# Joint output by pairs of groups on column halves with context loads begun in the phase before, and the vision output product with its weights standing

## The diff under test

Joint output: two groups (a pair, 8 sequences) are projected together, group 0 of a pair into partitions 0 to 63 and group 1 into 64 to 127. Everything behind it works on pairs: 8 rounds in place of 16. The RMS norm's square sum is worked out from the layer norm's sum of squares, so that the second square and the second reduction go. The context buffers are now four pairs deep and live from the phase before; three pairs are loaded from that phase's last pass on, ahead of its last stores, and the fourth pair right behind these.

Vision: the weights stand and the attended values move, four matmuls of 512 columns to a half of the images, the two column halves of the array in turn. The result comes out turned, so ScalarE copies it to SBUF and four transposes turn it back. Both halves' products come ahead of both turn-backs. The two fillers between them are gone.

```diff
 class JointOutWeights:
-    KT, LOADS = 4, 1
+    KT, LOADS, AHEAD = 4, 1, 4
...
+    def load_ctx(self, sp, landed, q):
+        for c in range(2):
+            for b in range(GB):
+                image = GB * (2 * q + c) + b
+                sp.dma_start(self.cx[q % self.AHEAD][:, c, b].rearrange("p k t -> p (k t)"),
+                             self.dram["ctx_d"][image:image + 1].rearrange("b (p n) -> p (b n)", p=128)).then_inc(landed[q % self.AHEAD], 16)
...
 # vision, tensor
         def attend(f, i):
-            if f:
-                fill(pe, m, 1, 2)
             pe.wait_ge(act_s.sem, act_s.at(f"u{f}1", i))
-            for g in range(G):
-                for k in F2:
-                    mm = pe.matmul(ps[:, 4 * f, g * C:(g + 1) * C], mixed[f][:, k, g].rearrange("c j r -> c (j r)"), wvo[:, i, k, :], start=k == 0, stop=k == 1)
+            for k in F2:
+                for q in F2:
+                    mm = pe.matmul(ps[C * q:C * q + C, 4 * f, :], wvo[:, i, k, :], mixed[f][:, k, 4 * q:4 * q + 4].rearrange("c g j r -> c (g j r)"),
+                                   start=k == 0, stop=k == 1)
+            mm.then_inc(pe_s.mark(f"wide{f}"), 1)
+        def turn_back(f, i):
+            pe.wait_ge(act_s.sem, act_s.at(f"wide{f}", i))
+            for g in range(4):
+                mm = pe.transpose(ps[:, 4 * f + 1, g * 128:(g + 1) * 128], aT[f][:, g * 128:(g + 1) * 128], m.ident[:])
             mm.then_inc(pe_s.mark(f"attended{f}"), 1)
...
-            attend(0, i)
-            attend(1, i)
+            for f in F2:
+                attend(f, i)
+            for f in F2:
+                turn_back(f, i)
...
 # vision, scalar
+        def copy_wide(f, i):
+            act.wait_ge(pe_s.sem, pe_s.at(f"wide{f}", i))
+            act.activation(aT[f][:], ps[:, 4 * f, :], ACT.Copy).then_inc(act_s.mark(f"wide{f}"), 1)
...
 # joint attention, sync: behind the last pass's loads
+        for s in range(NBP):
+            sp.wait_ge(stored[s].sem, stored[s].at(AHEAD * PAIR // NBP - 1))
+        for k in range(AHEAD - 1):
+            m.joint_out_weights.load_ctx(sp, m.ctx_landed, k)
         for s in range(NBP):
             store(s, NP - 1, dve_v.at(f"ctx{last_unit[s]}", NP - 1))
+        m.joint_out_weights.load_ctx(sp, m.ctx_landed, AHEAD - 1)
...
 # joint output, sync
+        for q in range(NQ):
+            if q + AHEAD < NQ:
+                sp.wait_ge(pe_o.sem, pe_o.at(f"out{q}"))
+                W.load_ctx(sp, cl, q + AHEAD)
+            if q >= 2:
+                store(q - 2)
...
 # joint output, tensor
             for half in range(2):
                 for k in range(KT):
-                    mm = pe.matmul(ps[0:C, 2 * s + half, 0:2 * T], woT[:, k, :], cx[s][:, 2 * half:2 * half + 2, k, :], start=k == 0, stop=k == KT - 1)
+                    for c in range(2):
+                        mm = pe.matmul(ps[C * c:C * c + C, 2 * s + half, 0:2 * T], woT[:, k, :], cx[slot][:, c, 2 * half:2 * half + 2, k, :],
+                                       start=k == 0, stop=k == KT - 1)
...
             for j in range(GJ):
-                mm = pe.transpose(ps[0:TM, 4 + s, j * C:(j + 1) * C], oT[s][:, j * TM:(j + 1) * TM], m.ident[0:C, 0:C])
+                mm = pe.transpose(ps[0:TM, TURNED + j // 4, j % 4 * 2 * C:(j % 4 + 1) * 2 * C], oT[q % 2][:, j * TM:(j + 1) * TM], m.ident[:])
...
 # joint output, vector: normal(q), in place of a second square and reduction
+            dve.tensor_tensor(part[:, at], ss[:, at], rstd[:, at], ALU.mult).then_inc(S.mark(f"part{q}"), 1)
+            dve.wait_ge(S.sem, S.at(f"part{q}"))
+            dve.tensor_tensor(power[:, at], part[:, at], rstd[:, at], ALU.mult).then_inc(S.mark(f"power{q}"), 1)
...
-        for g in range(NG + 1):
-            if g < NG:
-                centre(g)
-            if g:
-                square_sum(g - 1)
-            if g < NG:
-                variance(g)
-            if g:
-                scale(g - 1)
-            if g < NG:
-                normal(g)
+        for q in range(NQ + 1):
+            if q < NQ:
+                centre(q)
+            if q:
+                scale(q - 1)
+            if q < NQ:
+                variance(q)
+                normal(q)
```

More of the change, by code:

```diff
@@ L275, in __init__ @@
         self.wo = stack.enter_context(nc.sbuf_tensor("po_wo", [C, 128, self.KT], F32, side="right"))
+        self.cx = [stack.enter_context(nc.sbuf_tensor(f"po_cx{s}", [128, 2, GB, self.KT, T], F32, side="right")) for s in range(self.AHEAD)]
         self.landed = landed
+    def load_ctx(self, sp, landed, q):
[4 more added lines that the diff above has]
+                             self.dram["ctx_d"][image:image + 1].rearrange("b (p n) -> p (b n)", p=128)).then_inc(landed[q % self.AHEAD], 16)
     def load(self, sp):
@@ L666, in vit_phase @@
     mixed = two("v_mixed", [2 * C, H // 2, G, 4, R])
+    aT = two("v_attended_t", [2 * C, 4 * 128])
     gl = two("v_gelu", [MLP, G * 4, R])
@@ L671, in vit_phase @@
     both = lambda *names: [f"{n}{f}" for n in names for f in F2]
-    pe_s = Steps(nc, m.whole, "vit_pe", ["h_turned0", "t_proj0", "h_turned1", "scores0", "t_proj1", "scores1"] + [f"mixed{x}" for x in fq] + both("attended")
+    pe_s = Steps(nc, m.whole, "vit_pe", ["h_turned0", "t_proj0", "h_turned1", "scores0", "t_proj1", "scores1"] + [f"mixed{x}" for x in fq] + both("wide", "attended")
                  + ["f_turned0", "mlp10", "f_turned1", "mlp20", "mlp11", "mlp21"])
-    act_s = Steps(nc, m.whole, "vit_act", ["ha0", "hb0", "t0", "ha1", "hb1"] + both("exp") + [f"u{x}" for x in fq]
+    act_s = Steps(nc, m.whole, "vit_act", ["ha0", "hb0", "t0", "ha1", "hb1"] + both("exp") + [f"u{x}" for x in fq] + both("wide")
                   + ["std_f0", "hf0", "std_f1", "gelu0", "hf1", "gelu1"])
@@ L769, in turn_mlp @@
         def turn_mlp(f, i):
-            fill(pe, m, 4 * f + 1, 4)
+            fill(pe, m, 4 * f, 4)
             pe.wait_ge(dve_s.sem, dve_s.at(f"ln{f}_xh", i))
@@ L862, in scalar @@
                     copy_mixed(f, q, i)
+            for f in F2:
+                copy_wide(f, i)
             deviation_mlp(0, i)
@@ L898, in add_bias, with add_rows @@
             dve.tensor_tensor(X4[f], X4[f], rows[:, i].unsqueeze(1).broadcast_to([128, G, C]), ALU.add).then_inc(S.mark(f"{step}{f}"), 1)
-        def add_rows(step, bias, f, bank, i):
-            flat = X4[f].rearrange("p g c -> p (g c)")
+        def add_rows(step, bias, f, added, i):
             dve.wait_ge(S.sem, S.at(f"{bias}{f}", i))
-            dve.tensor_tensor(flat, ps[:, bank, :], flat, ALU.add).then_inc(S.mark(f"{step}{f}"), 1)
+            x = X4[f] if len(added.shape) == 3 else X4[f].rearrange("p (q g) c -> p q g c", q=2)
+            dve.tensor_tensor(x, added, x, ALU.add).then_inc(S.mark(f"{step}{f}"), 1)
             dve.wait_ge(S.sem, S.at(f"{step}{f}", i))
@@ L944, in vector @@
                 dve.wait_ge(pe_s.sem, pe_s.at(f"attended{f}", i))
-                add_rows("x_attn", "x_bo", f, 4 * f, i)
+                turned = ps[:, 4 * f + 1, :].rearrange("p (g q c) -> p q g c", g=4, q=2)
+                add_rows("x_attn", "x_bo", f, turned, i)
                 norm(dve, S, f, i, act_s.sem, act_s.at(f"std_f{f}", i), 1)
@@ L949, in vector @@
                 dve.wait_ge(pe_s.sem, pe_s.at(f"mlp2{f}", i))
-                add_rows("x_mlp", "x_b2_", f, 4 * f + 2, i)
+                add_rows("x_mlp", "x_b2_", f, ps[:, 4 * f + 2, :].rearrange("p (g c) -> p g c", c=C), i)
                 norm(dve, dve_a, f, i + 1, act_a.sem, act_a.at(f"std{f}", i + 1), 2)
@@ L2068, in joint_out_phase @@
     J, KT = NB * T // TM, 4
+    NQ, PJ = NB // (2 * GB), 2 * GJ
     sb = lambda n, s, d=F32: st.enter_context(nc.sbuf_tensor(n, s, d))
[L2070 to L2074, removed]
@@ L2075, in joint_out_phase @@
-    zt = [sb(f"po_z{s}", [TM, GJ, C]) for s in range(2)]
-    zT = [sb(f"po_zt{s}", [C, GT]) for s in range(2)]
+    W = m.joint_out_weights
+    wo, wl, woT = W.wo, W.landed, sb("po_wot", [128, KT, C])
+    cx, cl, AHEAD = W.cx, m.ctx_landed, W.AHEAD
+    oT = [sb(f"po_ot{s}", [2 * C, GT]) for s in range(2)]
+    sq = [sb(f"po_sq{s}", [TM, PJ, C]) for s in range(2)]
+    mean, ss, std, rstd, part, power = (sb(f"po_{n}", [TM, J]) for n in ("mean", "ss", "std", "rstd", "part", "power"))
+    eps, eps_rms = sb("po_eps", [128, 1]), sb("po_eps_rms", [128, 1])
@@ L2077, in joint_out_phase @@
+    zt = [sb(f"po_z{s}", [TM, GJ, 2, C]) for s in range(2)]
+    zT = [sb(f"po_zt{s}", [2 * C, GT]) for s in range(2)]
     ps = m.psum
-    Z = 6
+    TURNED, Z = 4, 6
     S1 = lambda n, steps: Steps(nc, m.whole, n, steps)
-    cl = [m.whole.enter_context(nc.semaphore(f"po_ctx_landed{s}")) for s in range(2)]
     stored = [m.whole.enter_context(nc.semaphore(f"po_z_stored{s}")) for s in range(2)]
-    over = lambda name: [f"{name}{k}" for k in range(NG)]
-    pe_w, dve_w = S1("po_pe_w", ["wot"]), S1("po_dve_w", ["eps", "wot"])
@@ L2084, in joint_out_phase @@
```

(206 more changed lines are left out.)

12 lines of the change are left out of this document (1 added, 11 removed).

## The computation

```python
# vision, per layer i (Bsz = 64, 17 tokens, DIM = 64)
o = jnp.einsum('bhqk,bhkd->bhqd', a, v)
o = o.transpose(0, 2, 1, 3).reshape(Bsz, -1, HEADS * DH)
x = x + o @ Wo[i] + bo[i]
h = _ln(x, ff_ln_g[i], ff_ln_b[i])
x = x + jax.nn.gelu(h @ W1[i] + b1[i], approximate=False) @ W2[i] + b2[i]
...
# joint attention on h of 64 x 145 x 64
ctx = ctx.transpose(0, 2, 1, 3).reshape(b, H * KD, s)      # 512 x 145 per sequence
out = jnp.einsum('bcp,oc->bop', ctx, Wo)
...
h = h + out.transpose(0, 2, 1)
# the next stage starts with a layer norm and an RMS norm of h
h = h + _L0_ffn_ref(_layernorm(h, axis=-1), ...)
```

## The kernel as it stood

| what | value |
|---|---|
| median of three runs | 1749.22 us |
| the profiled execution's own time | 1756.03 us |
| its span | 1753.9 us |
| TensorE / VectorE / ScalarE busy | 90% / 68% / 49% of the span |
| share of the chain that ended last: L2130, joint output's projection | 3% |
| the same: L745, vision's output product | 3% |
| granted TensorE clock, 205.5 to 219 us (vision, output product) | 0.50 |
| granted TensorE clock, 1045 to 1095 us (joint output) | 1.00 |
| DMA in 1045 to 1095 us | 221 GB/s, 16 engines 70% busy |
| VectorE, one pass over a group's 116x320 values (L2236, L2247, L2261) | 492 ns |

### Profiler output for the unedited kernel

The page is one execution under the profiler, slowest core; times in us unless marked ns, Lnnn a source line. Parts: engine busy times, 40 slices in busy tenths (PEclk is TensorE's granted clock), DMA queues, the critical chain, the costliest instruction groups (busy, mean ns, idle before and its releaser), DMA issues.

```text
span 1753.9 us, 42438 instructions
## 1 busy us (share of the span) xinstructions
PE 1579.0 (90%) x13520; PEld 1115.8 (64%) x13520; DVE 1192.0 (68%) x2529; ACT 858.0 (49%) x1931; POOL 345.4 (20%) x236
## 2 busy tenths in 40 slices
PE   7988889769958999999999799699998859999998
PEld 4656656635524888888888655588886723444443
DVE  6954555565644577777777556699997646667665
ACT  3333453316525577777777444355554524444443
POOL 1030000000100000000000000245454048566552
PEclk9967787769978799999999899699997569999999
DMA  9912000000054422222222366100000176655560
GB/s 181 166 40 100 1 2 1 1 7 1 15 118 93 85 61 67 66 66 67 60 67 67 100 213 209 36 22 22 22 23 15 41 135 130 132 115 114 123 132 9
DMA packets 187543, 128.30 MB, mean 73 GB/s; under 512 B 88248, under 2 KB 173353, under 8 KB 185961
## 3 DMA queue, kind: packets, MB, share of 16 engines
q1 hardware_dynamic: 187464, 127.27, 31.5%
HBM read 93.39 MB, written 33.56 MB: 72 GB/s over the span
## 4 chain that ended last, share of the span: by engine, by line
PE 65%; DVE 20%; issue 5%; ACT 4%; DMA 3%; SPq 2%; DVEq 0%; ACTq 0%; POOL 0%; POOLq 0%
PE banks L1931 9%; PE banks L3098 9%; PE banks L1900 6%; PE banks L3111 5%; PE banks L1912 4%; PE banks L2130 3%; PE banks L745 3%; PE banks L384 2%; PE banks L1926 2%; DVE ca_sc L2636 2%; DVE ex_hid L3213 2%; DVE ca_rows L2647 2%; PE banks L1882 2%; DVE ca_mx L2631 2%; PE banks L2767 2%
## 5 line engine op out<-in xcount | busy, mean ns | idle before, releaser
L3170 ACT ACTIVATE ex_silu<-banks 128x464 f32<-128x464 f32 (+2 forms) x220 | 122.5, 557 | 185.2 <-PE banks L3099 181.1
L3236 POOL TENSOR_TENSOR ex_gz<-ex_z,ex_gate_rows 64x928 f32<-64x928 f32 x80 | 180.1, 2281 | 101.1 <-DMA ex_gate_rows<-gates_d 100.6
L2024 DVE TENSOR_REDUCE jo_max<-banks 116x4 f32<-116x580 f32 x160 | 121.9, 762 | 81.8 <-PE banks L1900 81.8
L2697 POOL TENSOR_TENSOR ca_k<-ca_t 128x290 f32<-128x290 f32 x32 | 25.7, 805 | 737.0 <-DVE ca_t L2623 737.0
L1931 PE MATMUL banks<-jo_v,jo_pt 128*116 128x65 f32 x1280 | 166.8, 274 | 0.0
L3098 PE MATMUL banks<-ex_z,ex_wup 64*128 64x464 f32 x320 | 151.2, 573 | 10.9 <-issue 10.9
L1931 PEld LDWEIGHTS banks<-jo_v,jo_pt 128*116 128x116 f32 x1280 | 145.0, 184 | 21.7 <-issue 1.0
L3099 PE MATMUL banks<-ex_gz,ex_wup 64*128 64x464 f32 x320 | 151.2, 573 | 0.0
L3206 DVE TENSOR_TENSOR ex_hid<-banks,ex_silu 128x464 f32<-128x464 f32 x160 | 100.2, 635 | 65.1 <-ACT ex_silu L3170 63.6
L2028 DVE TENSOR_TENSOR jo_sc<-banks,jo_max 116x580 f32<-116x580 f32 x160 | 121.9, 762 | 10.9
L1900 PE MATMUL banks<-jo_x,jo_q 64*116 64x145 f32 x1280 | 124.5, 314 | 1.0 <-ACT jo_q L1971 1.0
(11 more groups left out here) (456 smaller groups left out, 3547.0 us busy)
## 6 DMA issues: line engine op xcount, KB each, us to landing
po_cx<-ctx_d SPq DMA_DIRECT2D x64, 290.0 KB, 3.9
ex_gate_rows<-gates_d SPq DMA_DIRECT2D x20, 928.0 KB, 7.0
ctx_d<-jo_ctx SPq DMA_DIRECT2D x64, 280.0 KB
img<-in_x SPq DMA_DIRECT2D x96, 128.0 KB, 6.4
ex_gate_tail<-gates_d SPq DMA_DIRECT2D x160, 76.1 KB
jo_x<-xt_d SPq DMA_DIRECT2D x128, 36.2 KB, 2.0
ca_z<-zt_d SPq DMA_DIRECT2D x64, 72.5 KB, 2.2
ex_z<-zt_d SPq DMA_DIRECT2D x40, 116.0 KB, 2.6
```

Source lines behind the costliest of these rows:

```text
L2024: dve.tensor_reduce(mx[u][:].rearrange("p (j r) -> p j r", r=2), scored, X, ALU.max).then_inc(dve_sc.mark(f"max{n}"), 1)
L3170: act.activation(silu[n % 3][0:k], ps[0:k, 2 * (n % 3), 0:N], ACT.Silu).then_inc(act_s.mark(f"s{n}"), 1)
L3236: pool.tensor_tensor(gz[s][low, 2 * k:2 * k + 2].rearrange("c e (j p) -> c e j p", j=JG), z[s][low].rearrange("c (j p) -> c j p", j=JG).un ...
```

## Timing with the edit

Run time went down by 2.3%.

| | before | after |
|---|---|---|
| median of the runs, four each | 1751.34 us (1749.07 to 1755.15) | 1712.32 us (1706.32 to 1713.22) |
| ratio, 95% interval | | 0.9771 (0.9744 to 0.9798) |
| the profiled execution's own time | 1756.03 us | 1712.8 us |
| its span | 1753.9 us | 1711.0 us |

The change takes 39 us off by the medians; the two profiled executions differ by 42.9 us in their spans. These spans can be laid side by side at four places that both traces have: vision's last operation (L957 before, L982 after), the start of the last context operation of the joint attention (L2043, L2074), VectorE's copy of joint output's turned weights (L2224, L2243), and the first matmul of the causal attention (L2413, L2430).

What follows compares the result with a forecast made beforehand. Joint output was taken as bound by TensorE and at times its loads, with loads the limit after the change. Joint output's 32 us and vision's 4 gave 1749 - 32 - 4 = 1713; predicted 1714 us, 1704 to 1728 in 8 of 10 cases.

Steps and rivals of the forecast that it cites:

- The column halves overlap; a pair takes little over 4.1 us: Joint output's projection: two groups on the two column halves take little over 4.1 us instead of 8.2.
- The loads become the limit, at 10.5 us a pair: Joint output: loads need 10.5 us a pair, against about 6 us for TensorE and about 7 us for VectorE.
- Three pairs come in under the joint attention's last pass, and that is worth much: Joint output's loads: three pairs land during the joint attention's last pass; the fourth, issued near 1000 us, lands near 1012.
- The tail stays near 14 us, plus a few: Joint output's end: 4 us of projection, the old tail of about 14 us and a few us lost, ending near 1075.
- 32 us in joint output: Joint output's phase, which ran to about 1107 us, ends near 1075: 32 us saved.
- a possible loss: Joint attention's end: early loads delay the last stores of the context, a smaller loss given no size.
- Vision saves 4 us: Vision: a half's products take about 4.3 us instead of 7.09; 1 us saved a layer, 4 in all.
- a lower clock follows: Vision: with fewer fillers the clock may be lower behind the new products; no size given.
- The strongest way to slower: Column halves run one after the other: joint output saves only about 9 us, vision loses about 5 a layer; 1760 us.

## Afterwards

### Why the time came out as predicted, and which sizes did not

The forecast was 1714 us with a range of 1704 to 1728; the median is 1712.32 us. The main cause of the 39 us is that joint output's projection now works on two groups at once, in the two column halves of TensorE: a pair's sixteen matmuls take 4.06 us, where eight matmuls of one group took 4.07 us. Before the change the projections of this phase ran over 87.4 us. With early, deep loads but single groups the projections ran over 85.3 us; in pairs over 50.7 us. With the pairs kept but their groups' matmuls put one group after the other they ran over 73.5 us and the kernel took 1733.4 us, so the alternating order alone carries 23 of the 35 us. That order still overlapped four records of each pair (7.04 us, not the 8.1 us of two groups in full), so the share of the overlap is larger than 23 us. At 1.1 us more in each of the eight pairs it would be about 32 us (an estimate), which leaves some 3 us for having half as many rounds; no run separates the two. Nor was the other part of the change tried alone, the second square and reduction that are gone: VectorE is busy for 5.7 of the 6.81 us of a round, and one more pass of 0.82 us would still fit (an estimate).

Step by step:

- **The column halves overlap; a pair takes little over 4.1 us.** Right: 4.06 us. The Trainium skill says in "TensorE: Matmul & The Clock Gate", Part 3 (Packing small matmuls), that matmuls which leave a part of the array idle can be put into different tiles of it and run there at the same time. The trace agrees: the factor here is 2.0.
- **The loads become the limit, at 10.5 us a pair.** Wrong, the step that missed most. It took the 5.25 us that one group's load needed when two buffers held it back (217 GB/s, with gaps) for the speed of the DMA. The waits for loads that it read as a limit were worth little: early, deep loads with single groups shortened the stretch of projections from 87.4 to 85.3 us. With pairs in flight the same loads ran at about 390 GB/s, 6.1 us a pair. The rounds follow at 6.81 us, set by the handovers between TensorE and ScalarE around the projection, and no load stands in the chain after the first. Even with all loads issued in the phase itself the kernel took 1715.1 us, with rounds just as short.
- **Three pairs come in under the joint attention's last pass, and that is worth much.** They did come in, but by the traces it is worth only 5.4 us: 8.2 us less in joint output's phase, 2.8 us more at the joint attention's end, where four more us of load issues stand between the last context and the phase's end. The times do not tell the two kernels apart.
- **The tail stays near 14 us, plus a few.** Right as summed up: the forecast left 17 us between the last projection and the end. From the last projection to the last store's landing it was 13.1 us and is 17.8 us, since VectorE's passes over the last pairs take 0.82 us each and not 0.49, with nothing beside them.
- **32 us in joint output.** Measured 33.6 us with the joint attention's end counted in. That this came so near is luck. Counted from the copy of the turned weights, the forecast had the last pair's projection start at 53 us: four loads at 10.5 us behind the fourth pair's landing at 11 us. It started at 47.1 us: the last four pairs took 27 us in place of 42, but the fourth pair's projection only started at 19.8 us. The rounds of the first three pairs (8.2, 5.6 and 5.6 us) had no term in the sum, because the loads were held to be the limit. The 2.5 us at the end of the joint attention were named as a possible loss and left out of the sum too.
- **Vision saves 4 us.** It saved 7.7 us between the two traces; with vision put back alone the kernel took 1719.9 us, and the trace shows 8.8 us. The step that failed is the time of the new products. The forecast kept the granted clock of 0.50 that the old product had to its end, and put 4.3 us on a half, 8.6 us on both, with a first add 1.6 us later than before, which left only 0.1 us for the copy and the turn-back. In the trace both took 4.98 us, copy and turn-back 0.6 us behind them, and the first add came 1.5 us earlier. Part of this is the clock, which was 0.53 over the first 2.85 us and 1.00 behind them, 0.73 on the mean. The rest is the size: at 0.50 the pairs of records followed each other every 0.86 us, so eight of them would have taken about 7.1 us (an estimate). The second add was forecast some 5 us earlier and came 3.7 us earlier. The first half's transposes for the MLP then come 5.6 us earlier, but behind them the clock is lower than it was (0.72 against 0.91; eight transposes take 1.91 us where they took 1.35 or less), and the second half waits for VectorE. Of the 5.6 us, 2.1 us a layer are left at the next layer's first transposes, where the forecast had 1 us. That a lower clock follows was forecast; why it is granted at all is not shown.
- **The strongest way to slower**, halves one after the other at 1760 us, did not come. Its measured likeness, with the two groups of a pair one after the other in joint output alone, is 1733 us, still 21 us faster than the kernel before it.

The time difference has one more part that no change explains: 2.9 us between vision's end and the joint attention's end, where the code is the same but for the loads issued in its last pass. The five kernels of the experiments, whose code there differs in these loads alone, took from 636.9 to 644.5 us for it (before 642.2, after 639.3), so the 2.9 us lie within its scatter.

### What to carry to other kernels

A matmul that fills half of TensorE's columns leaves the other half free: give it a second, independent group and alternate the two matmul by matmul. A load time read from a kernel that lets in the loads of one group at a time is no bandwidth; before it is made a limit, look at the GB/s and the engines' busy share beside it. After such a change look for the next limit in the handovers, and for what doubled widths cost at the end, where nothing overlaps them.

### What the runs showed of the hardware

- Two f32 matmuls in different column halves start 3 to 8 ns apart and both run at full rate: 32 records in 4.06 us, 16 records of one half in 4.07 us.
- The overlap reaches over order to a point. With eight matmuls of one half ahead of eight of the other, the first four records of the second half ran beside the last four of the first (1.1 us saved in 8.1 us), and no more.
- One core drew about 390 to 400 GB/s from DRAM with 290 KB loads in flight, 16 engines over 90% busy, while TensorE kept its 4.06 us. The Trainium skill, "DMA: Bandwidth & Descriptors", section "Bandwidth", lists 341 GB/s for a load of 1 MB and 425 GB/s for one of 16 MB, issued from GpSimd. The trace, with loads issued from SyncE, lies between these. The same loads, let in one group at a time, came to 217 GB/s on the mean, about the pace of the projections.
- SyncE's order is a cost of its own: an issue of a 290 KB load mostly takes 0.43 to 0.47 us of its queue, and a store behind eight of them started 3.7 us late and took 6.2 us to land, where stores with nothing beside them took 2.3 to 2.5 us. With one group's four loads between the stores no projection waited. Two such waits cost 11 us by the medians (1754.1 against 1743.2 us) and 16 us in the traces' joint output (123.9 against 107.8 us).
